# Cross-attention and mixture-of-experts layer: four DRAM sums for the expert rows in place of two

## The chip, the cores and the metric

One core of one Trainium2 chip runs the whole layer as one program. The metric is the device time of one execution in microseconds (us); of several runs the median is quoted. TensorE is called PE here, VectorE DVE, ScalarE ACT, GpSimd POOL, and SP is the engine that issues the plain DMA transfers. POOL issues the indirect transfers, whose row addresses come from an index tile.

## The reference, cut to what matters

There are 16 batches of 128 tokens, each token a row of 256 floats (1 KB).

```
x = x + xattn(layernorm(x), ctx)        # 16 heads, 4 key/value heads, width 128
x = x + moe(layernorm(x))
moe:  scores = softmax(x @ w_cls.T)     # 64 columns: 32 real experts, 32 empty ones
      idx    = top_k(scores + bias, 8)  # 8 of the 64 for every token
      w      = scores[idx] / sum * 1.5
      each real expert takes its first 128 tokens (in token order) and drops the rest
      y[e]   = (silu(rows @ gate[e]) * (rows @ up[e])) @ down[e]
      out[t] = (sum over its experts of w * y[e][t]) * (1 + weight on empty experts)
```

What matters below is the last line: the outputs of 32 experts, 128 rows each, have to be added up by token.

## The kernel before

**The attention stage** handles the batches in eight groups of two (`GS = 2`, `NG = 8`). Each group has eight slots, one for each key/value head and batch, and all engines walk the same list of slots (`slots`, L221). At slot 0 of the next group DVE adds the attention output to the input `xr` (L726) and leaves `x2`, which SP stores to DRAM (`residual`, L318 to L321). The group's routing follows in later slots; it leaves for every token and chosen expert a row of a DRAM table `expert_rows` (32 experts by 128 rows of 289 floats: the normalised token, its token number, its 32 expert weights). POOL scatters these rows with indirect transfers (L1019), 112 of them during the stage and the last group's 16 after it.

**The token sums.** Each of the `NACC = 2` DRAM arrays `token_sums` has a 1 KB row for every one of the 2048 tokens and 128 spare rows for empty table rows. The first holds `x2` itself, so that adding to it also adds the residual; the second starts at zero. Token `t * 128 + p` (batch t, place p) has row `t * 128 + p`, so a partition p of the view `acc_v` (L252) holds 16 rows that lie 128 KB apart, and a transfer between SBUF and a sum moves runs of 1 KB.

**The expert stage** runs over the 32 experts as a pipeline that each engine writes down once per step e (`expert` on each engine). SP loads expert e's 128 table rows into one of `NXE = 8` buffers `xe` (L347). In step e, in this order, PE transposes the rows of expert e+2 (L534), multiplies expert e+1 with its gate and up weights (L375), transposes the activation of e (L551) and multiplies expert e-1 with its down weights (L557). DVE forms the activation (L970), copies its transpose (L974) and scales the output by the token's weight into one of `NYS = 4` buffers `ysb` (L980). POOL then adds the 128 rows of `ysb` to a token sum with an indirect transfer that adds in DRAM (L1075, called an add below). Sum `e % 2` takes expert e. These steps were a hardware loop of eight steps with some written out ahead and behind.

The waits that order this stage:

- POOL starts add e when `ysb` is written and when the add before it **to the same sum** has landed (two adds to one row must not overlap). These are the two waits ahead of L1075.
- SP reloads an `xe` buffer, for expert e, when add e-8, which read its token numbers from that buffer, has landed (L347).
- DVE overwrites a `ysb` buffer, for expert e, when add e-4 has landed (ahead of L980).

**The end.** When all adds to a sum have landed, SP reads it back into SBUF in four chunks of four batches (L362), into the space of weights that are no longer needed; DVE adds the two sums chunk by chunk (L989), and SP stores each chunk to the output (L366).

**The start.** Right after the attention weights SP clears the whole table (L298), the spare rows of the first sum (L302) and the whole second sum (L303), then loads the context of group 1, ten experts' weights (L308, L310), the inputs of group 2 (L262, L265) and, when the attention weights are split into two halves, fourteen more experts' weights. All of SP's transfers stand in one queue and are issued in program order. POOL waits for the three clears once, at the first scatter. Later, SP's loop over groups stores `x2` (L320), loads the next `xr` (L321) and the inputs of the group after (L262, L265); LN1 of those inputs (L777) follows two slots on.

Of the kernel before, what the change touches and what calls it, by code (L numbers as in the profile page):

```python
# [58 lines left out]
NACC = 2  # L59
# [3 lines left out]
RESIDENT = 24  # L63

# [8 lines left out]
def xattn_moe_program(nc, x, ctx_in, mask, Wq, bq, Wk, bk, Wv, bv, Wo, qn_w, kn_w, w_cls, bias, w_gu, w_dn, out):  # L73
# [3 lines left out]
    with ExitStack() as stack:  # L77
# [95 lines left out]
        init_done, x2_stored, rows_out = sem("init_done"), sem("x2_stored"), sem("rows_out")  # L173
# [32 lines left out]
        summed = sem("summed")  # L206
# [26 lines left out]
        def expert_steps(eng, step):  # L233

            inside = lambda e: 0 <= e < E
            for e in range(-2, NXE):
                step(e // NXE, e % NXE, inside)
            with eng.Fori(1, E // NXE - 1) as j:
                for v in range(NXE):
                    step(j, v, lambda e: True)  # L240
            for e in range(E - NXE, E + 2):
                step(e // NXE, e % NXE, inside)
# [17 lines left out]
        def _(sp):  # L260
# [30 lines left out]
            for g in range(NKV):  # L291
# [810 lines left out]
```

## Time and profile before

| what | value |
|---|---|
| median of three runs | 618.96 us |
| the three runs | 617.64 to 619.83 us |
| span of the profiled execution, first to last instruction | 618.6 us |
| PE busy in that span | 488.7 us (79%) |
| POOL busy in that span | 396.1 us (64%) |
| attention stage | to about 507 us |
| expert stage, from the first add's issue to the last one's landing | 520 to 599 us |
| reading back, last additions, output | to 618.6 us |

The profile is one execution, and its rows come from that one alone. Its span lies 0.36 us below the median of the runs. A busy engine is not by itself what sets the time: the expert stage and the end are read from who waits for whom there.

### The profile page before, as it was taken

What the parts mean: (1) busy time and instruction counts of PE and PEld (TensorE: products, weight loads), DVE (VectorE), ACT (ScalarE), POOL (GpSimd) and SP (SyncE); (2) the same over time, 40 slices, a digit from 0 to 9 for tenths busy, and PEclk for the clock granted to TensorE, in tenths of its full rate; (3) what the DMA queues carried; (4) which work ended last, traced back from release to release, by engine and by line L of the source; (5) the groups of instructions that cost most, each with busy time, mean ns of one, the idle gap of its engine ahead of it and who ended that gap; (6) DMA issues with size and microseconds to landing.
All of it is one profiled execution on the core that took longest, in us unless ns stands there. A gap on an engine that the chain in (4) does not pass through costs nothing.

```text
span 618.6 us, 13701 instructions
## 1 busy us (share of the span) xinstructions
PE 488.7 (79%) x4203; PEld 414.3 (67%) x4203; DVE 424.5 (69%) x1443; ACT 382.4 (62%) x1348; POOL 396.1 (64%) x577
## 2 busy tenths in 40 slices
PE   3889999999989999999899899999762008777700
PEld 2677889988878887988788788878542006555500
DVE  4678888989878887997888798698673203333303
ACT  3588888988878877887788788778631003222200
POOL 1255555547885887688688858867857662666640
PEclk9989999999998998999999999999986557999965
DMA  6999093002100200110020001003401004767669
GB/s 181 347 308 361 24 311 99 19 3 80 34 9 2 75 6 0 34 42 7 0 62 21 0 11 32 7 2 115 136 1 29 6 7 94 119 109 120 95 121 330
DMA packets 56096, 51.93 MB, mean 84 GB/s; under 512 B 7746, under 2 KB 54505, under 8 KB 56052
## 3 DMA queue, kind: packets, MB, share of 16 engines
q1 hardware_dynamic: 45300, 45.04, 23.8%
q0 software_dynamic: 10752, 6.35, 7.4%
q8 instruction: 22, 0.36, 0.2%
q14 instruction: 22, 0.18, 0.1%
HBM read 33.74 MB, written 34.42 MB: 110 GB/s over the span
## 4 chain that ended last, share of the span: by engine, by line
POOL 30%; issue 19%; PE 14%; DVE 13%; DMA 12%; ACT 7%; SPq 3%; POOLq 1%; DVEq 0%
POOL expert_rows L1019 14%; DMA token_sums<-q_parts 8%; POOL prob L1058 8%; PE bank L375 8%; POOL norm L1031 5%; ACT prob L639 4%; DVE prob L918 3%; PE bank L481 2%; PE bank L519 2%; DVE nb L927 2%; POOL v_l L1038 1%; DMA arena<-token_sums 1%; DVE pT_l L889 1%; DMA q_parts<-expert_rows 1%; DMA arena<-L_xattn_Wq 1%
## 5 line engine op out<-in xcount | busy, mean ns | idle before, releaser
L1058 POOL TENSOR_SCALAR prob<-prob,rps 128x128 f32<-128x128 f32 x256 | 100.8, 394 | 80.2 <-DVE rps L956 63.2
L1019 POOL DMA_INDIRECT expert_rows<-sendbuf,slot_idx x112 | 114.1, 1019 | 34.6 <-issue 29.5
L639 ACT ACTIVATE prob<-prob,nb 128x128 f32<-128x128 f32 x256 | 99.2, 390 | 18.8 <-DVE nb L927 18.4
L375 PE MATMUL bank<-xT_h,arena 128*128 128x256 f16 x512 | 99.8, 283 | 3.1 <-DVE xT_l L753 3.1
L1031 POOL TENSOR_TENSOR norm<-norm_arg,mhalf 128x5 f32<-128x5 f32 x65 | 77.1, 1187 | 28.4 <-DVE norm_arg L903 23.4
L481 PE MATMUL bank<-wo_h,oT_h 128*128 128x256 f16 x256 | 70.2, 274 | 9.6 <-DVE oT_l L894 9.5
L519 PEld LDWEIGHTS bank<-ones,q_sq 128*128 128x128 f32 x512 | 67.6, 194 | 11.6 <-ACT q_sq L623 3.0
L1075 POOL DMA_INDIRECT token_sums<-q_parts x32 | 49.5, 1547 | 39.3 <-DVE q_parts L980 26.8
L918 DVE SCALAR_TENSOR_TENSOR prob<-bank,norm,mask_sb 128x128 f32<-128x128 f32 x256 | 71.6, 341 | 2.1 <-PE bank L375 2.1
L375 PE MATMUL bank<-xT_l,arena 128*128 128x256 f16 x256 | 72.3, 282 | 0.0
L481 PE MATMUL bank<-wo_h,oT_l 128*128 128x256 f16 x256 | 69.9, 273 | 0.0
L481 PE MATMUL bank<-wo_l,oT_h 128*128 128x256 f16 x256 | 69.9, 273 | 0.0
L519 PE MATMUL bank<-ones,q_sq 128*128 128x1 f32 x512 | 61.8, 242 | 2.0 <-ACT q_sq L623 2.0
L970 DVE TENSOR_TENSOR prob<-prob,bank 128x128 f32<-128x128 f32 x32 | 9.2, 288 | 77.3 <-ACT prob L673 77.3
L375 PEld LDWEIGHTS bank<-xT_h,arena 128*128 128x128 f16 x512 | 52.4, 102 | 11.8 <-DVE xT_l L753 4.8
L632 ACT ACTIVATE kn<-kv_sb,norm 128x128 f32<-128x128 f32 x64 | 26.1, 408 | 53.8 <-POOL norm L1031 53.4
L943 DVE SCALAR_TENSOR_TENSOR q_parts<-bank,bq_s,q_parts 128x256 f16<-128x256 f32 x128 | 55.3, 473 | 2.0 <-ACT q_sq L623 2.0
L375 PE MATMUL bank<-kT_h,q_parts 128*128 128x128 f16 x512 | 55.9, 225 | 0.0
L623 ACT ACTIVATE q_sq<-bank,bq_s 128x256 f32<-128x256 f32 x128 | 54.3, 487 | 0.0
L669 ACT COPY q_sq<-bank 128x256 f32<-128x256 f32 x32 | 11.9, 372 | 68.3 <-PE bank L534 68.1
L618 ACT ACTIVATE q_parts<-bank,bq_s 128x256 f16<-128x256 f32 x128 | 53.8, 476 | 0.0
L534 PE MATMUL bank<-ident,q_parts 128*128 128x128 f32 x64 | 13.9, 302 | 48.6 <-DMA q_parts<-expert_rows 48.5
(146 smaller groups left out, 1355.7 us busy)
## 6 DMA issues: line engine op xcount, KB each, us to landing
expert_rows<-empty_row SPq DMA_DIRECT2D x1, 4624.0 KB, 22.0
q_parts<-expert_rows SPq DMA_DIRECT2D x32, 144.5 KB, 2.4
arena<-token_sums SPq DMA_DIRECT2D x8, 512.0 KB, 8.1
arena<-L_ffn_w_gate_up SPq DMA_DIRECT2D x2, 1792.0 KB, 10.6
arena<-L_ffn_w_gate_up SPq DMA_DIRECT2D x2, 1280.0 KB, 12.7
token_sums<-zeros SPq DMA_DIRECT2D x1, 2176.0 KB, 14.8
xg<-x SPq DMA_DIRECT2D x8, 256.0 KB, 3.3
cg<-ctx SPq DMA_DIRECT2D x8, 256.0 KB, 2.8
```

Of the source, the lines that this page charges most:

```text
L375: mm = pe.matmul(out_ap, lhsT=w, rhs=m, start=(n == 0), stop=(n == len(terms) - 1))
L481: mm = pe.matmul(out_ps[:, b1 * H:(b1 + 1) * H], lhsT=o[:, h, :], rhs=w[:, g1 * HPG + h, :], start=(n == 0 and g1 == 0 and b1 == 0), stop= ...
L519: mm = pe.matmul(m1[:, col:col + 1], lhsT=q_sq[:, n, bb, :], rhs=ones[:, :], start=True, stop=True)
L618: ins = act_e.activation(qT_h[:, h, :], q_ps[rw % 2][:, n * GT:(n + 1) * GT], ACT.Identity, bias=bq_s[:, h:h + 1])
L623: ins = act_e.activation(q_sq[:, n, :, :].rearrange("p b t -> p (b t)"), q_ps[rw % 2][:, n * GT:(n + 1) * GT], ACT.Square, bias=bq_s[:, h: ...
L639: ins = act_e.activation(p_h, p_h, ACT.Exp, bias=nb[r % 2][:, h:h + 1], accum_out=psm[r % 2][:, h:h + 1])
L918: ins = dve.scalar_tensor_tensor(prob[r % 2][:, h, :], s_ps[:, h * P:(h + 1) * P], c_q, mask_sb[:, :], ALU.mult, ALU.add)
L943: ins = dve.scalar_tensor_tensor(qT_l[:, h, :], q_ps[rw % 2][:, n * GT:(n + 1) * GT], bq_s[:, h:h + 1], qT_h[:, h, :], ALU.add, ALU.subtract)
L1019: pool.indirect_dma_start(out=table, out_offset=bass.IndirectOffsetOnAxis(ap=idx[:, bb, k:k + 1], axis=0), in_=rows[:, bb, :], in_offset=N ...
L1031: pool.tensor_tensor(norm[:, (r + AHEAD_K - 1) % UPG, :], norm_arg[:, :], mhalf[:, :], ALU.pow).then_inc(norm_ready, 1)
L1058: ins = pool.tensor_scalar(prob[k][:, h, :], prob[k][:, h, :], rps[k][:, h:h + 1], P_SCALE, ALU.mult, ALU.mult)
L1075: pool.indirect_dma_start(out=accs[n % NACC], out_offset=bass.IndirectOffsetOnAxis(ap=xe[n][:, H:H + 1].bitcast(U32), axis=0), in_=ysb[n % ...
```

## The change

`NACC` goes from 2 to 4, and `ACC_OF` says which sum takes which expert: 0, 1, 2 in turn for the first 21 experts, then 1, 2, 3 in turn for experts 21 to 29, then 2 and 3, so that the last four experts go to 2, 3, 2, 3. So sum 0 takes its last row at expert 20, sum 1 at 27, sum 2 at 30 and sum 3 at 31. Token numbers become `p * 16 + t`: the 16 rows of a partition lie next to each other (16 KB), and a chunk of four batches is one run of 4 KB. The loops over the expert steps and SP's loop over groups are written out. SP clears the table after the inputs of group 2, ahead of the first expert weights, and clears the sums in the first four passes of its loop over groups, one sum each. After the expert stage it reads four sums instead of two, each when its last add has landed, and DVE adds three pairs instead of one.

```diff
-NACC = 2
+NACC = 4
 ACC_ROWS = T + CAP
...
+ACC_OF = [(e + 1) % 3 for e in range(21)] + [1, 2, 3, 1, 2, 3, 1, 2, 3, 2, 3]
...
         def expert_steps(eng, step):
 
-            inside = lambda e: 0 <= e < E
-            for e in range(-2, NXE):
-                step(e // NXE, e % NXE, inside)
-            with eng.Fori(1, E // NXE - 1) as j:
-                for v in range(NXE):
-                    step(j, v, lambda e: True)
-            for e in range(E - NXE, E + 2):
-                step(e // NXE, e % NXE, inside)
+            for e in range(-2, E + 2):
+                step(e, lambda k: 0 <= k < E)
+
+        def adds_through(e):
+
+            return 16 * sum(ACC_OF[k] == ACC_OF[e] for k in range(e + 1))
...
-        acc_v = [a.rearrange("(t p) d -> p t d", p=P) for a in accs]
+        acc_v = [a[0:T, :].rearrange("(p t) d -> p t d", p=P) for a in accs]
...
-        sum_a = arena[:, 0:B * H].rearrange("p (t d) -> p t d", d=H)
-        sum_b = arena[:, B * H:2 * B * H].rearrange("p (t d) -> p t d", d=H)
+        sums = [arena[:, n * B * H:(n + 1) * B * H].rearrange("p (t d) -> p t d", d=H) for n in range(NACC)]
...
             sp.wait_ge(consts, 2)
-            sp.dma_start(table.rearrange("(e p) w -> p e w", p=P),
-                         empty_row[:, :].rearrange("p (o w) -> p o w", o=1).to_broadcast([P, E, ROW])).then_inc(init_done, 16)
-            n_zero = ACC_ROWS // P
-            zero_v = zeros[:, :].rearrange("p (o w) -> p o w", o=1)
-            sp.dma_start(acc_v[0][:, B:, :], zero_v.to_broadcast([P, n_zero - B, H])).then_inc(init_done, 16)
-            sp.dma_start(acc_v[1], zero_v.to_broadcast([P, n_zero, H])).then_inc(init_done, 16)
+            def clear_table():
+                sp.dma_start(table.rearrange("(e p) w -> p e w", p=P),
+                             empty_row[:, :].rearrange("p (o w) -> p o w", o=1).to_broadcast([P, E, ROW])).then_inc(table_clear, 16)
+
+            def clear_sum(n):
+                if n > 0:
+                    zero_v = zeros[:, :].rearrange("p (o w) -> p o w", o=1)
+                    sp.dma_start(acc_v[n], zero_v.to_broadcast([P, B, H])).then_inc(sums_clear, 16)
+                sp.dma_start(accs[n][T:, :], zeros[:, :]).then_inc(sums_clear, 16)
...
             sp.wait_ge(cT_done, 1)
             load_ctx(1)
+            next_inputs(1)
+            clear_table()
             load_experts(STAGED, RESIDENT - STAGED, ld_w)
-            next_inputs(1)
             sp.wait_ge(w_low, len(PIECES))
             load_experts(0, STAGED, ld_w)
-            with sp.Fori(0, NG - 2 - 1) as m:
+            for m in range(NG - 3):
                 residual(m)
                 next_inputs(m + 2)
+                if m < NACC:
+                    clear_sum(m)
...
-            def load_rows(j, n):
-                if not isinstance(j, int) or j > 0:
-
-                    sp.wait_ge(added[n % NACC], 16 * (j * (NXE // NACC) - NXE // NACC + n // NACC + 1))
-                sp.dma_start(xe[n], table[bass.ds((j * NXE + n) * CAP, CAP), :]).then_inc(ld_xe[n], 16)
...
-            sp.wait_ge(y_done, E)
             sp.wait_ge(x2_stored, 16 * NG)
-            for n, dst in enumerate((sum_a, sum_b)):
-                sp.wait_ge(added[n], 16 * E // NACC)
+            for e in range(E):
+                if e >= NXE:
+                    sp.wait_ge(added[ACC_OF[e - NXE]], adds_through(e - NXE))
+                sp.dma_start(xe[e % NXE], table[e * CAP:(e + 1) * CAP, :]).then_inc(ld_xe[e % NXE], 16)
+
+            for n in range(NACC):
+
+                sp.wait_ge(y_done, -(-(n + 1) * B * H // EW))
+                sp.wait_ge(added[n], 16 * ACC_OF.count(n))
                 for c in range(CH):
                     t = slice(c * B // CH, (c + 1) * B // CH)
-                    sp.dma_start(dst[:, t, :], acc_v[n][:, t, :]).then_inc(ld_acc[n][c], 16)
+                    sp.dma_start(sums[n][:, t, :], acc_v[n][:, t, :]).then_inc(ld_acc[n][c], 16)
...
-                        dve.tensor_scalar(tokf[:, :], tokf[:, :], float(GT), None, ALU.add).then_inc(tok_step, 1)
+                        dve.tensor_scalar(tokf[:, :], tokf[:, :], float(GS), None, ALU.add).then_inc(tok_step, 1)
...
-                    wait(dve, added[(v - 5) % NACC], 16 * (j * (NXE // NACC) + (v - 5) // NACC + 1))
-                    dve.tensor_scalar(ysb[n % NYS], y_ps[(v - 1) % 2][:, 0:H],
-                                      xe[n][:, bass.ds(e + H, 1)], None, ALU.mult).then_inc(y_ready, 1)
+                    if e - 1 >= NYS:
+                        dve.wait_ge(added[ACC_OF[e - 1 - NYS]], adds_through(e - 1 - NYS))
+                    dve.tensor_scalar(ysb[n % NYS], y_ps[(e - 1) % 2][:, 0:H],
+                                      xe[n][:, H + e:H + e + 1], None, ALU.mult).then_inc(y_ready, 1)
...
-            for c in range(CH):
-                t = slice(c * B // CH, (c + 1) * B // CH)
-                dve.wait_ge(ld_acc[0][c], 16)
-                dve.wait_ge(ld_acc[1][c], 16)
-                dve.tensor_tensor(sum_a[:, t, :], sum_a[:, t, :], sum_b[:, t, :], ALU.add).then_inc(summed, 1)
+            for n in range(1, NACC):
+                for c in range(CH):
+                    t = slice(c * B // CH, (c + 1) * B // CH)
+                    dve.wait_ge(ld_acc[0][c], 16)
+                    dve.wait_ge(ld_acc[n][c], 16)
+                    if n > 1:
+                        dve.wait_ge(part_sum, (n - 2) * CH + c + 1)
+                    dve.tensor_tensor(sums[0][:, t, :], sums[0][:, t, :], sums[n][:, t, :],
+                                      ALU.add).then_inc(summed if n == NACC - 1 else part_sum, 1)
...
-            pool.iota(tokf[:, :], pattern=[[P, GS]], base=0, channel_multiplier=1,
+            pool.iota(tokf[:, :], pattern=[[1, GS]], base=0, channel_multiplier=B,
...
-                        pool.wait_ge(init_done, 48)
+                        pool.wait_ge(table_clear, 16)
...
+            pool.wait_ge(sums_clear, 16 * (2 * NACC - 1))
...
-                    wait_apart(pool, y_ready, j * NXE + v)
-
-                    wait_apart(pool, added[n % NACC], 16 * (j * (NXE // NACC) + (v - 1) // NACC))
-                    pool.indirect_dma_start(out=accs[n % NACC],
+                    n, a = (e - 1) % NXE, ACC_OF[e - 1]
+                    pool.wait_ge(y_ready, e)
+                    wait(pool, added[a], adds_through(e - 1) - 16)
+                    pool.indirect_dma_start(out=accs[a],
...
```

The steps of PE, ACT and DVE in the expert stage are otherwise the same, with the step's number in place of the loop's register.

## Rows read from the trace of the kernel before

**Rows 1.** The page, first part: busy time, share of the span, instructions.

```profile
PE 488.7 (79%) x4203; PEld 414.3 (67%) x4203; DVE 424.5 (69%) x1443; ACT 382.4 (62%) x1348; POOL 396.1 (64%) x577
```

**Rows 2.** Windows: stretch, length, busy PE, PEld, DVE, ACT, POOL, clock, DMA share, GB/s.

```profile
100.00:200.00 100.00, 97.72 (x933) 87.00 (x933) 88.03 (x316) 82.66 (x301) 65.76 (x110) 0.98 0.10 31
...
520.00:560.00 40.00, 31.07 (x155) 22.82 (x154) 15.35 (x51) 11.14 (x35) 24.89 (x17) 1.00 0.66 105
```

**Rows 3.** Chain that ended last, expert stage: start, length, what.

```profile
524.89 3.85 DMA token_sums<-q_parts
...
528.92 2.54 DMA q_parts<-expert_rows
...
531.59 0.43 PE bank L534 x2
...
533.87 0.49 DVE q_parts L980
...
535.10 4.02 DMA token_sums<-q_parts
...
539.98 3.81 DMA token_sums<-q_parts
```

**Rows 4.** Timeline of POOL, 518 to 600 us: the adds (32 rows).

```profile
520.37 1.56 POOL L1075 DMA_INDIRECT token_sums<-q_parts  x1 [11.84 <-DVE q_parts L980]
...
535.10 1.55 POOL L1075 DMA_INDIRECT token_sums<-q_parts  x1 [1.91 <-DVE q_parts L980]
...
593.95 1.55 POOL L1075 DMA_INDIRECT token_sums<-q_parts  x1 [1.21 <-DMA token_sums<-q_parts]
595.80 1.54 POOL L1075 DMA_INDIRECT token_sums<-q_parts  x1 [0.30 <-issue]
```

**Rows 5.** Timeline of DVE: the seventh of the 32 outputs scaled at L980.

```profile
531.17 0.48 DVE L980 TENSOR_SCALAR q_parts<-bank,q_parts 128x256 f32<-128x256 f32 x1
```

**Rows 6.** Waits, 516 to 600 us: total us, times, longest.

```profile
POOL token_sums L1075 <- DVE q_parts L980: 26.8, 13, 11.8
```

**Rows 7.** Landing times, lines L1075 (the adds) and L347 (the loads of rows).

```profile
DMA to landing us min/median/max: 3.6/3.8/4.7
...
DMA to landing us min/median/max: 2.1/2.4/3.6
```

**Rows 8.** DMA queues, 518 to 600 us: packets, MB, share of 16 engines.

```profile
q0 software_dynamic: 4608, 4.20, 44.6%
q1 hardware_dynamic: 3569, 3.67, 18.0%
```

**Rows 9.** Chain that ended last, the end; then line L366 (output stores).

```profile
597.79 0.39 SPq L362
...
604.37 8.52 DMA arena<-token_sums
...
612.99 1.22 DVE arena L989
...
DMA to landing us min/median/max: 4.0/4.1/4.4
```

**Rows 10.** GB/s in 40 slices: 600 to 612.5 us, then 15 to 18 us.

```profile
GB/s 269 328 285 298 325 328 380 383 383 383 383 383 364 357 351 347 344 351 351 341 354 347 341 354 357 341 351 341 354 347 347 347 354 341 351 351 347 374 393 380
...
GB/s 14 10 20 48 75 14 65 150 120 113 58 89 85 171 164 167 164 222 246 273 386 389 328 328 410 328 355 328 382 328 437 382 410 410 437 383 410 410 437 382
```

**Rows 11.** Timelines of SP and then DVE in the attention stage.

```profile
23.18 13.96 SPq L302 DMA_DIRECT2D token_sums<-zeros  x1
...
58.10 0.71 SPq L265 DMA_DIRECT2D cg<-ctx  x1
...
100.66 0.38 SPq L262 DMA_DIRECT2D xg<-x  x1
...
116.42 0.74 DVE L777 BATCH_NORM_STATS2 st<-xg 128x6 f32<-128x256 f32 x2
```

**Rows 12.** The page, DMA issues: KB each, us to landing.

```profile
expert_rows<-empty_row SPq DMA_DIRECT2D x1, 4624.0 KB, 22.0
```

More of the change, by code:

```diff
@@ L205, in xattn_moe_program @@
                              "y_ready"))
-        summed = sem("summed")
+        summed, part_sum = sem("summed"), sem("part_sum")
         passed = sem("passed")
@@ L365, in _ @@
                 sp.wait_ge(summed, c + 1)
-                sp.dma_start(out_v[:, t, :], sum_a[:, t, :]).then_inc(out_stored, 16)
+                sp.dma_start(out_v[:, t, :], sums[0][:, t, :]).then_inc(out_stored, 16)
             sp.wait_ge(out_stored, 16 * CH)
-            sp.wait_ge(init_done, 48)
         @block.tensor
@@ L524, in _, with expert @@
             slots(pe, slot)
-            def expert(j, v, has):
-                e = j * NXE + v
+            def expert(e, has):
                 if has(e + 2):
-                    n = (v + 2) % NXE
-                    pe.wait_ge(ld_xe[n], 16 * (j + (v + 2) // NXE + 1))
+                    n = (e + 2) % NXE
+                    pe.wait_ge(ld_xe[n], 16 * ((e + 2) // NXE + 1))
                     wait(pe, xeT_ready, e + 1)
                     for c in range(C):
-                        mm = pe.transpose(xe_ps[v % 2][:, c * P:(c + 1) * P], xe[n][:, c * P:(c + 1) * P], ident[:, :])
+                        mm = pe.transpose(xe_ps[e % 2][:, c * P:(c + 1) * P], xe[n][:, c * P:(c + 1) * P], ident[:, :])
                     mm.then_inc(xeT_done, 1)
                 if has(e + 1):
-                    k = (v + 1) % 2
+                    k = (e + 1) % 2
                     pe.wait_ge(xeT_ready, e + 2)
                     wait(pe, act_ready, e)
-                    if isinstance(j, int) and j < 0:
+                    if e + 1 == 0:
                         pe.wait_ge(ld_w, 16 * 2 * (C + 1))
                         pe.wait_ge(ld_wl, 16 * (C + 1))
+                    w0 = (e + 1) * EW
                     products(gu_ps[k][:, 0:2 * I],
-                             [(xeT[k][:, c, :], arena[:, bass.ds((e + 1) * EW + c * 2 * I, 2 * I)]) for c in range(C)]
+                             [(xeT[k][:, c, :], arena[:, w0 + c * 2 * I:w0 + (c + 1) * 2 * I]) for c in range(C)]
                              ).then_inc(gu_done, 1)
@@ L550, in expert @@
                     wait(pe, aT_ready, e - 1)
[L551 removed]
+                    pe.transpose(aT_ps[e % 2][:, 0:P], act[e % 2], ident[:, :]).then_inc(aT_done, 1)
                 if has(e - 1):
[L554 removed]
+                    k = (e - 1) % 2
                     pe.wait_ge(aT_ready, e)
                     wait(pe, y_ready, e - 2)
[L557 removed]
+                    pe.matmul(y_ps[k][:, 0:H], lhsT=aT[k], rhs=arena[:, (e - 1) * EW + C * 2 * I:e * EW],
                               start=True, stop=True).then_inc(y_done, 1)
@@ L662, in _, with expert @@
             act_e.activation(k_sq[:, 0:1], k_sq[:, 0:1], ACT.Silu)
-            def expert(j, v, has):
-                e = j * NXE + v
+            def expert(e, has):
                 if has(e + 2):
@@ L962, in _, with expert @@
             slots(dve, slot)
-            def expert(j, v, has):
-                e = j * NXE + v
+            def expert(e, has):
                 if has(e + 1):
-                    k = (v + 1) % 2
+                    k = (e + 1) % 2
                     dve.wait_ge(silu_done, e + 2)
@@ L1067, in _, with expert @@
             pool.wait_ge(x2_stored, 16 * NG)
-            def expert(j, v, has):
-                if has(j * NXE + v - 1):
-                    n = (v - 1) % NXE
-                    wait_apart(pool, y_ready, j * NXE + v)
-                    wait_apart(pool, added[n % NACC], 16 * (j * (NXE // NACC) + (v - 1) // NACC))
-                    pool.indirect_dma_start(out=accs[n % NACC],
+            pool.wait_ge(sums_clear, 16 * (2 * NACC - 1))
+            def expert(e, has):
+                if has(e - 1):
+                    n, a = (e - 1) % NXE, ACC_OF[e - 1]
+                    pool.wait_ge(y_ready, e)
+                    wait(pool, added[a], adds_through(e - 1) - 16)
+                    pool.indirect_dma_start(out=accs[a],
                                             out_offset=bass.IndirectOffsetOnAxis(ap=xe[n][:, H:H + 1].bitcast(U32), axis=0),
                                             in_=ysb[n % NYS], in_offset=None, bounds_check=ACC_ROWS - 1,
-                                            oob_is_err=True, compute_op=ALU.add).then_inc(added[n % NACC], 16)
+                                            oob_is_err=True, compute_op=ALU.add).then_inc(added[a], 16)
             expert_steps(pool, expert)
```

18 lines of the change are left out of this document (5 added, 13 removed).

## The prediction

> **What bounds the kernel now.** I read the page first and then left it. Busy shares say little: PE is busy for 79% of the span [rows 1], but that is the attention stage, which the change hardly touches. The windows show two different kernels: from 100 to 200 us PE works for 97.72 of 100 us and the DMA engines are 10% busy; from 520 to 560 us PE works for 31.07 of 40 and the DMA share is 0.66 [rows 2]. So the expert stage is not bound by PE. The chain of waits in that stage is a row of adds, each begun after the landing of the one two before it [rows 3].
>
> The timeline of POOL gives the pace. Even adds start at 520.37 (add 0) and 593.95 (add 30): 73.58 us for 15 steps, 4.905 us for a pair [rows 4]. The second of a pair follows 1.85 us behind the first (595.80 less 593.95): 1.55 of POOL and 0.30 of issue. Add 6 starts at 535.10 and lands 4.02 later, at 539.12; add 8 starts at 539.98 [rows 3]. So 0.86 us pass from a landing to the next add on that sum, and the mean landing time of the even adds is 4.905 - 0.86 = 4.05 us, within the 3.6 to 4.7 of all adds [rows 7].
>
> The list of waits says otherwise: 26.8 us of POOL's idle time are put down to DVE's L980 [rows 6]. That should not be taken at its word. Output 6 was written at 531.17 + 0.48 = 531.65 [rows 5], yet add 6, which needs it, started at 535.10 with L980 named as releaser [rows 4]. It waited for add 4 to land.
>
> **A second loop lies just beneath.** Row loads wait for adds too: buffer e is refilled when add e-8 has landed, and PE meets the rows of e+2 before it multiplies e-1. So the output of e waits for the rows of e+3, and these for add e-5. The chain shows one such loop: add 2 starts at 524.89 and lands 3.85 later; the load of expert 10 starts at 528.92 and takes 2.54; PE begins it at 531.59; the scaled output of expert 7 is there at 533.87 + 0.49 = 534.36; the next add of POOL starts at 535.10, 0.74 later, the same lag as any output needs [rows 3]. That makes 10.21 us for five experts with a landing of 3.85, of which 6.36 is not the landing. With the mean landing of 4.05 it is 10.41, or 2.08 per expert. Today it is hidden, as a pair costs 4.905, or 2.45 per expert.
>
> **The change, part by part.**
>
> *Third sum.* By the sums alone an expert costs (4.05 + 0.86) / 3 = 1.64 us. That is below POOL's 1.85, and both are below the 2.08 of the second loop, so that loop is what is late next. Adds then come as four steps of 1.85 and one longer one, 10.41 in all. Add 25 starts five loops after 520.37, at 572.4; add 28 three POOL steps later, at 578.0. The last four share two sums, so add 30 waits for add 28: 578.0 + 4.91 = 582.9, and it lands at 586.9. Before, it landed at 593.95 + 3.77, so at about 597.7, when SP starts to read back [rows 9]. Gain: 10.8 us. Bounds: with landings of 3.6 and loads of 2.1 [rows 7] the loop is 9.5 and POOL's 1.85 all but binds; with 4.7 and 3.0 (loads go up to 3.6) it is 11.5, and add 30 lands at 594.1, a gain of only 3.6.
>
> *Four sums to read.* Sums 0 and 1, 4.19 MB, are now read while adds still run. They stand in SP's queue behind the load for expert 31, which waits for add 23: 520.37 + 4 x 10.41 + 3 x 1.85 + 4.05 = 571.6. So no row load is queued behind them, and what they can slow is the last eight adds, through the same DMA engines. The queue of the adds held the engines for 44.6% of 82 us with 4608 packets, 36 transfers of 128 rows [rows 8]: 1.02 us each. From 571.6 to 586.9 there are 15.3 us, of which eight adds take 8.2. The reads need 12.0 us at the 350 GB/s of today's read-back, or 11.0 at 383, the mean of the last 20 slices from 15 to 18 us, when the query weights with their 2 KB runs come in [rows 10]. Thus 3.9 to 4.9 us of reading are left when add 30 lands.
>
> *Longer runs.* Sums 2 and 3 are again 4.19 MB at the end, now in runs of 4 KB. No row has such runs; the nearest, 2 KB, gives 11.0 us against 12.0, and I take no more than that as the gain; nothing is the other bound.
>
> *The end in sum.* Before, 597.7 to 604.37 + 8.52 = 612.9, so 15.2 us, from add 30's landing to the last chunk's [rows 9], of which 12.0 was data and 3.2 start-up. After: leftover 3.9 to 4.9 and 11.0 to 12.0 of data in a queue already running, 14.9 to 16.9; or, if the adds' engine time overlaps with reads and nothing is left over, 11.0 + 3.2 = 14.2. I take 15.5. The last 5.7 us (last addition 1.22, output store landing in 4.1 [rows 9]) stay.
>
> *A rule against the new layout.* The query weights are read with 8 KB between rows and go at 383 GB/s [rows 10]; a new sum has 16 KB between partitions, so by rows nothing is lost. The Trainium skill, DMA: Bandwidth & Descriptors, section Latency and other measured facts, says that copies whose per-partition row pitch is a large power of two slow down: 207 GB/s at 512 KiB, 103 at 4 MiB. By its 207 the last 4.19 MB would take about 20 us in place of 11 (an estimate from that page). No run here shows such a pitch; it is a rival below.
>
> *More additions.* DVE adds twelve chunks of 1.22 us where it added four [rows 9]. The four for sum 1 run before sum 2 has landed, the four for sum 2 while sum 3 comes in at 1.4 us a chunk (11.0 / 8). Cost zero; without that cover, up to 8 x 1.22 = 9.8 us.
>
> *Clears moved.* Three sums, 2.1 MB each, go behind the group inputs of passes two to four of SP's loop, whose first pass issues its inputs at 100.66 us [rows 11] (it clears spare rows only). A pass is one group, some 51 us (from there to the stage's end near 507, by eight). SP took 13.96 us over such a clear when its queue was full [rows 11], and the engines are 10% busy in this stage [rows 2]. Queued behind a clear are the store of `x2`, the residual input and the inputs of the next pass, which come most of a pass later; POOL's scatters share the engines but POOL does not wait for them. Cost zero; if the cover were gone, at most 3 x 14 us. The table, 22.0 us at worst [rows 12], now starts near 58.1 us, after the inputs of group 2 [rows 11], with 9.4 MB of weights behind it (27 us at 350 GB/s): all through by about 107 us. The inputs of group 3, issued at 100.66, may land some us late, but LN1 uses them at 116.42 [rows 11]. Zero again, and no gain at the start, since no engine waited there for what the clears held up. POOL's new wait for the clears is met by about 310 us, long before the first add. The written-out loops drop a few register instructions of 0.03 to 0.06 us; zero within +-1 us in all.
>
> Sum against the profile: 586.9 + 15.5 + 5.7 = 608.1 on a span of 618.6, whose median lies 0.36 higher: **608.5 us**, 10.5 less than now.
>
> **The rivals.**
>
> *POOL's pace.* The second loop runs in 9.5 us and does not bind: add 28 starts at 520.37 + 28 x 1.85 = 572.2, add 30 lands at 572.2 + 4.9 + 4.05 = 581.1, and the leftover reads grow by the time saved in part: 17 + 5.7, about 604. Against it stands the median landing of 3.8 with median load of 2.4. Chance 0.10.
>
> *Not the sums at all.* If the list of waits were right, the outputs of DVE would hold the adds and a third sum would change nothing in the pace. The reads would mostly fit into the last eight adds: about 618. Against it: output 6 above. Chance 0.07.
>
> *The layout.* Runs that lie a power of two apart fall on the same part of DRAM and the last 4.19 MB go at half speed: 11 to 12 us more, about 620. For it there is no row; against it the 383 GB/s. The Trainium skill's page named above is the source of this mechanism. Chance 0.04.
>
> *Slower: adds bound by the engines, not by latency.* If a landing grows with the adds in flight, three in place of two make 4.05 x 3 / 2 = 6.1 us. The loop is then 12.46, add 30 starts at 595.1 and lands at 601.2, and with 15.2 + 5.7 behind it and 0.36 the time is 622.5. It decides from a mean landing of 5.6 us on: 520.37 + 6 x (5.6 + 6.36) + 5.6 = 597.7, today's landing. For it: a DMA share of 0.66 [rows 2]. Against it: an add holds an engine for 1.02 of its 4.05 us. Chance 0.07.
>
> **How the numbers follow.** The forecast has the remaining 0.72. The range goes from 602 (POOL's pace with 14.2 at the end: 581.1 + 14.2 + 5.7 + 0.36 = 601.4, rounded inward) to 615 (add 30 lands at 594.1, 15.2 behind it: 615.4). It leaves out the last three rivals and the far ends of the bounds, about 2 in 10. A measurement of this kernel can tell 0.3%, or 1.9 us, from no change. Faster: 0.72 + 0.10 = 0.82. Within: the pace unchanged and the layout, 0.11. Slower: 0.07.
>
> **What would show it.** In the new profile adds should come in fives, four gaps of 1.85 and one of 2.5 to 3.5, with PE waiting for row loads before the longer one; add 30 should start near 583 and the reads of sum 0 should be issued near 572; landings should stay below 5 us before that and may reach 6 after. The attention stage should end where it did, near 507. I am wrong if gaps of about 3 us follow every second or third add, if landings rise above 5.6 throughout, if the last two sums take over 16 us, or if DVE or PE waits for an input in the first 300 us.

## The result, and the profile after

The changed kernel takes 615.58 us (median of 18 runs, 610.8 to 619.32), the kernel before took 619.75 beside it (18 runs, 617.64 to 622.8). The ratio is 0.9931, with an interval of 0.9912 to 0.9951: faster by 0.7%, some 4.2 us, where 10.5 were forecast. The median lies 0.6 us above the range. The profiled execution of the changed kernel took 616.16 us, on a span of 614.3.

The first part of the page (busy time, share of the span, instructions) and the windows (columns as in rows 2):

```profile
PE 488.2 (79%) x4203; PEld 412.6 (67%) x4203; DVE 434.2 (71%) x1451; ACT 382.2 (62%) x1348; POOL 396.3 (65%) x577
```

```profile
100.00:200.00 100.00, 97.66 (x928) 86.78 (x926) 87.53 (x309) 82.40 (x301) 66.08 (x110) 0.98 0.23 73
520.00:560.00 40.00, 35.75 (x183) 26.43 (x182) 17.71 (x60) 13.03 (x41) 29.56 (x20) 1.00 0.74 123
572.00:586.00 14.00, 6.67 (x31) 4.49 (x30) 4.77 (x15) 1.58 (x5) 7.40 (x5) 0.90 0.87 211
600.00:606.00 6.00, 0.00 (x0) 0.00 (x0) 4.89 (x5) 0.00 (x0) 0.00 (x0) 0.50 1.02 416
```

The busy shares tell nothing again: DVE has 9.7 us more, its eight new additions, and the rest is as in [rows 1]. The windows tell it by stage. The attention stage takes the clears for nothing: the DMA share goes from 0.10 to 0.23 and PE stays at 97.7 of 100 us [rows 2]. From 520 to 560 us POOL issues 20 adds where it issued 17. But from 572 to 586 it works on 5 in 14 us, while the DMA engines move 211 GB/s. The timeline of POOL shows where that stretch begins:

```profile
522.22 1.57 POOL L1074 DMA_INDIRECT token_sums<-q_parts  x1 [11.72 <-DVE q_parts L975]
...
529.65 1.55 POOL L1074 DMA_INDIRECT token_sums<-q_parts  x1 [0.30 <-issue]
531.85 1.54 POOL L1074 DMA_INDIRECT token_sums<-q_parts  x1 [0.65 <-DMA token_sums<-q_parts]
...
542.11 1.55 POOL L1074 DMA_INDIRECT token_sums<-q_parts  x1 [0.85 <-DMA token_sums<-q_parts]
...
571.68 1.54 POOL L1074 DMA_INDIRECT token_sums<-q_parts  x1 [0.69 <-DMA token_sums<-q_parts]
573.63 1.55 POOL L1074 DMA_INDIRECT token_sums<-q_parts  x1 [0.41 <-DMA token_sums<-q_parts]
575.49 1.54 POOL L1074 DMA_INDIRECT token_sums<-q_parts  x1 [0.30 <-issue]
582.13 1.55 POOL L1074 DMA_INDIRECT token_sums<-q_parts  x1 [5.10 <-DVE q_parts L975]
584.18 1.54 POOL L1074 DMA_INDIRECT token_sums<-q_parts  x1 [0.51 <-DVE q_parts L975]
586.68 1.55 POOL L1074 DMA_INDIRECT token_sums<-q_parts  x1 [0.96 <-DMA token_sums<-q_parts]
593.51 1.55 POOL L1074 DMA_INDIRECT token_sums<-q_parts  x1 [5.27 <-DMA token_sums<-q_parts]
```

Adds 0, 4, 5, 10 and then 25 to 31. Up to add 25 the pace is the forecast's: fives, 9.63 and 10.26 us for the first two and 49.46 / 5 = 9.89 on average, where pairs of 4.905 made 12.3 for five [rows 4]. The longer step is shorter than forecast (2.2 to 2.4 us up to add 25, not 2.5 to 3.5), and some fives have two or three of 2.0 to 2.2 in its place. Then add 28 comes 6.64 us after add 27, and add 31 comes 6.83 after add 30. The landing times of the adds (line L1074, to be read beside [rows 7]) and the chain that ended last name the reason:

```profile
DMA to landing us min/median/max: 3.7/3.9/9.7
```

```profile
569.45 3.92 DMA token_sums<-q_parts
...
573.63 9.73 DMA token_sums<-q_parts
...
584.18 8.51 DMA token_sums<-q_parts
...
593.51 6.00 DMA token_sums<-q_parts
...
599.57 5.21 DMA arena<-token_sums
```

Adds 0 to 24 land in 3.7 to 4.5 us, the next seven in 9.6, 9.7, 8.7, 3.7, 8.5, 7.8 and 6.0. As in [rows 6], a releaser misleads here: add 28 is put down to an output of DVE. The timeline of DVE shows two outputs ahead of it:

```profile
577.02 0.47 DVE L975 TENSOR_SCALAR q_parts<-bank,q_parts 128x256 f32<-128x256 f32 x1
...
581.41 0.48 DVE L975 TENSOR_SCALAR q_parts<-bank,q_parts 128x256 f32<-128x256 f32 x1 [2.90 <-DMA token_sums<-q_parts]
```

The first is output 28 and is written at 577.49, 4.6 us before add 28 starts. What add 28 waited for is add 25 on the same sum: 571.68 + 9.6 = 581.3, and 0.86 later, as before the change, POOL starts. The second is output 29, late for the same landing, since its buffer is that of output 25. The timeline of SP shows what began just then:

```profile
561.55 10.26 SPq L351 DMA_DIRECT2D q_parts<-expert_rows  x6
571.91 29.40 SPq L359 DMA_DIRECT2D arena<-token_sums  x16
```

From 571.91 on the sums are read, as forecast (572). The windows say when reads really ran:

```profile
578.00:581.00 3.00, 1.12 (x5) 0.44 (x3) 0.49 (x2) 0.00 (x0) 0.00 (x0) 1.00 1.06 315
...
582.00:584.00 2.00, 0.70 (x2) 0.30 (x2) 0.58 (x2) 0.00 (x0) 1.55 (x1) 0.82 0.37 77
584.00:586.00 2.00, 0.00 (x0) 0.00 (x0) 0.48 (x1) 0.00 (x0) 1.54 (x1) 0.50 0.82 104
586.00:590.00 4.00, 0.00 (x0) 0.00 (x0) 1.22 (x1) 0.00 (x0) 1.55 (x1) 0.50 0.97 319
```

Sum 0 comes in up to 582 or so. Sum 1 has to wait for add 27, which lands at 575.49 + 8.7 = 584.2. In between little moves. Add 28 starts in that gap and lands at 585.8, before the reads are at speed again (104 GB/s from 584 to 586): it is the one of the last seven that takes 3.7 us.

### The profile page after: what moved, and what is told of

It reads as the page before. It is cut to its first block, busy times and chain, and to the rows that moved or that the text cites. A ratio compares the mean times of both kernels' runs of the same rounds, so it can differ in the third digit from the quotient of the medians.

```text
span 614.3 us, 13423 instructions
## 1 busy us (share of the span) xinstructions
PE 488.2 (79%) x4203; PEld 412.6 (67%) x4203; DVE 434.2 (71%) x1451; ACT 382.2 (62%) x1348; POOL 396.3 (65%) x577
## 4 chain that ended last, share of the span: by engine, by line
POOL 30%; issue 19%; PE 15%; DVE 13%; DMA 12%; ACT 7%; SPq 2%; POOLq 1%; DVEq 0%
POOL expert_rows L1018 14%; POOL prob L1057 8%; PE bank L371 8%; DMA token_sums<-q_parts 8%; POOL norm L1030 5%; ACT prob L635 4%; PE bank L477 3%; DVE prob L913 2%; PE bank L515 2%; DMA q_parts<-expert_rows 2%; POOL v_l L1037 2%; DVE nb L922 1%; DMA arena<-L_xattn_Wq 1%; DVE pT_l L884 1%; DVE oT_l L889 1%
## 5 line engine op out<-in xcount | busy, mean ns | idle before, releaser
L515 PEld LDWEIGHTS bank<-ones,q_sq 128*128 128x128 f32 x512 | 68.2, 195 | 11.5 <-ACT q_sq L619 3.0
L1074 POOL DMA_INDIRECT token_sums<-q_parts x32 | 49.5, 1547 | 35.1 <-DVE q_parts L975 17.3
L371 PE MATMUL bank<-kT_h,q_parts 128*128 128x128 f16 x512 | 54.6, 222 | 0.0
L889 DVE SCALAR_TENSOR_TENSOR oT_l<-bank,oT_h 128x512 f16<-128x512 f32 x64 | 44.0, 687 | 11.8 <-ACT oT_h L641 11.2
L371 PE MATMUL bank<-arena,cT_h 128*128 128x256 f16 x256 | 46.8, 278 | 4.1 <-DVE lg L785 1.2
```

Source lines behind the costliest of these rows:

```text
L371: mm = pe.matmul(out_ap, lhsT=w, rhs=m, start=(n == 0), stop=(n == len(terms) - 1))
L515: mm = pe.matmul(m1[:, col:col + 1], lhsT=q_sq[:, n, bb, :], rhs=ones[:, :], start=True, stop=True)
L889: dve.scalar_tensor_tensor(oT_l[:, :, :].rearrange(flat), oT_ps[:, :], PV_DOWN, oT_h[:, :, :].rearrange(flat), ALU.mult, ALU.subtract).the ...
```

## The experiments

Ratios are to the kernel before on the same chip; two kernels ran once, beside it, and have none. The theory: **plain reads that run beside the adds stretch their landings**, and the fourth sum with its early reads gives back half of what three sums gain.

**Reads after all adds.** SP waits for every sum before it reads any.

```diff
+            for n in range(NACC):
+                sp.wait_ge(added[n], 16 * ACC_OF.count(n))
             for n in range(NACC):
```

> The changed kernel, but no sum is read back before the last add has landed. Theory (reads starve adds: an add in flight beside the 2 MB read of a finished sum lands only when most of that read is through): all 32 adds land within 3.6 to 5 us, the gap between adds stays near 1.97 us to the end, add 31 starts about 62 us after add 0 (71 in the changed kernel); all 8.4 MB are then read at the end, some 21 us at 400 GB/s, so the span is 616 to 619, no better than the changed kernel. Rival (the last four experts on two sums are what is slow): adds 28 to 31 keep gaps of 2 to 7 us and add 31 still starts about 70 us after add 0.

618.0 us, ratio 0.9977 [0.9955, 0.9998]. Landings of the adds:

```profile
DMA to landing us min/median/max: 3.6/3.8/4.8
```

No add lands late (the trace has no landing for the ten adds to sum 1; the other 22 stay within 4.8 us), and add 31 starts 63.25 us after add 0 instead of 71.29. So the theory holds and the rival, that the last four adds share two sums, does not. The time is still not better, as all 8.4 MB are now read at the end: reading early is worth 2 to 3 us net.

**The same reads from elsewhere.** The early reads take as many bytes from the context input.

```diff
-                    sp.dma_start(sums[n][:, t, :], acc_v[n][:, t, :]).then_inc(ld_acc[n][c], 16)
+                    src = acc_v[n] if n > 1 else ctx_in.rearrange("b s d -> (b s) d").rearrange("(p t) d -> p t d", p=P)
+                    sp.dma_start(sums[n][:, t, :], src[:, t, :]).then_inc(ld_acc[n][c], 16)
```

> The changed kernel, but in place of sums 0 and 1 the same amount of the context input is read at the same moments into the same places, so the output lacks what those two sums hold. Theory (any 2 MB of reads in SP's queue hold the adds back at the DMA engines): landings beside them reach 8 to 10 us as in the changed kernel, and add 31 starts 69 to 73 us after add 0. Rival (reads and adds meet in the DRAM that holds the sums): with the context's rows the landings stay below 6 us and add 31 starts 63 to 66 us after add 0.

613.97 us, one run. Landings of the adds:

```profile
DMA to landing us min/median/max: 3.7/3.9/8.8
```

Add 31 starts 70.19 us after add 0. So the theory holds: it is not that the reads touch the sums themselves, reads of another tensor do it too.

**The old order of tokens**, in 1 KB runs, with all the rest of the change.

```diff
-        acc_v = [a[0:T, :].rearrange("(p t) d -> p t d", p=P) for a in accs]
+        acc_v = [a[0:T, :].rearrange("(t p) d -> p t d", p=P) for a in accs]
```

(with the steps of the token numbers on POOL and DVE to match)

> The changed kernel with the old token order, so that sums are read, stored and cleared in runs of 1 KB. Theory (the amount of reading starves the adds): landings beside the reads of sums 0 and 1 still reach 8 to 10 us, the time is within 2 us of the changed kernel, a little above it for the shorter runs. Rival (the 4 KB runs do it, as one run holds a DMA engine four times as long): no landing above 6 us, add 31 starts 63 to 65 us after add 0 and the time falls to 608 to 611.

614.91 us, ratio 0.9923 [0.9892, 0.9954]: no slower than the whole change. The longest landing is 7.5 us, between the two expectations. The adds take 68.23 us from the first to the last, against 71.29 after and 61.32 with three sums and no early reads (below), so in these profiles the length of the runs has a part of some 3 us in a stretch of 10. The window of the read-back, near the end:

```profile
600.00:606.00 6.00, 0.00 (x0) 0.00 (x0) 4.88 (x5) 0.00 (x0) 0.00 (x0) 0.50 1.10 350
```

350 GB/s against 416 after: the longer runs do read faster, and the adds, stretched more, take it back.

**The order of tokens alone**, on the kernel before (two sums, cleared at the start).

```diff
-        acc_v = [a.rearrange("(t p) d -> p t d", p=P) for a in accs]
+        acc_v = [a[0:T, :].rearrange("(p t) d -> p t d", p=P) for a in accs]
...
-                        dve.tensor_scalar(tokf[:, :], tokf[:, :], float(GT), None, ALU.add).then_inc(tok_step, 1)
+                        dve.tensor_scalar(tokf[:, :], tokf[:, :], float(GS), None, ALU.add).then_inc(tok_step, 1)
...
-            pool.iota(tokf[:, :], pattern=[[P, GS]], base=0, channel_multiplier=1,
+            pool.iota(tokf[:, :], pattern=[[1, GS]], base=0, channel_multiplier=B,
```

> The kernel before with the new token order alone: two sums, clears at the start. Theory: the adds keep their pace of 4.9 us for two, the read-back of two sums in 4 KB runs takes 1 to 2 us less than 15.2, and the time is 1 to 2 us below that of the kernel before. Rival (the order of the tokens itself speeds the adds or slows them, by where their rows lie): the pair takes less than 4.7 or more than 5.1 us, and the time moves by over 3 us. The first add should start near 520.4 us if the later start of the changed kernel's adds, 522.2, comes from the moved clears, and anywhere if it is chance.

618.85 us, ratio 0.9969 [0.9942, 0.9996]. Adds still come in pairs of 4.86 us. By the ratio the order brings about 2 us by itself (0.2 to 3.6 by the interval). In the profile it lies at the end: 21.2 us from the start of add 31, where the kernel before takes 618.6 - 595.8 = 22.8.

**Three sums, no fourth.**

```diff
-NACC = 4
+NACC = 3
-ACC_OF = [(e + 1) % 3 for e in range(21)] + [1, 2, 3, 1, 2, 3, 1, 2, 3, 2, 3]
+ACC_OF = [(e + 1) % 3 for e in range(32)]
```

> The changed kernel with three sums in rotation to the end and no fourth, so nothing is read before add 29 has landed. Theory (reads starve adds): only the last two adds can be slowed, the gap stays near 1.97 us, add 31 starts 61 to 63 us after add 0, and three sums, 6.3 MB, are read at the end: span 608 to 611. Rival (adds slow down for their own number, not for the reads): landings grow in the last third all the same, add 31 starts 66 us or more after add 0, span 614 or more.

610.6 us, ratio 0.9841 [0.9806, 0.9876]: 5 us better than the whole change, with a piece of it left out. Timeline of POOL, the first and the last two adds:

```profile
521.60 1.57 POOL L1074 DMA_INDIRECT token_sums<-q_parts  x1 [11.60 <-DVE q_parts L975]
...
581.06 1.55 POOL L1074 DMA_INDIRECT token_sums<-q_parts  x1 [0.30 <-issue]
582.92 1.54 POOL L1074 DMA_INDIRECT token_sums<-q_parts  x1 [0.30 <-issue]
```

Add 31 starts 61.32 us after add 0. Only it runs beside reads for the whole of its landing, and it alone lands late, in 9.3 us; no add waits behind it. The theory holds.

**The reads paced.** The chunks of sums 0 and 1 are let go one by one, as adds 23, 25, 26, 27, then 28, 29, 30, 30 land.

```diff
                 for c in range(CH):
+                    if n < 2:
+                        gate = ((23, 25, 26, 27), (28, 29, 30, 30))[n][c]
+                        sp.wait_ge(added[ACC_OF[gate]], adds_through(gate))
                     t = slice(c * B // CH, (c + 1) * B // CH)
```

> The changed kernel with the reads of sums 0 and 1 spread out: each 512 KB chunk of them waits for one more add to land (adds 23, 25, 26, 27 for sum 0; 28, 29, 30, 30 for sum 1), so that no 2 MB stand in the queue at once. Theory (a burst of reads holds back the adds in flight until it is through): landings stay at or below 6 us, add 31 starts 64 to 66 us after add 0 (71.3 in the changed kernel), the span is 606 to 610. Rival (the DMA engines are simply full in the last eight adds, however the reads are spread): landings still reach 8 us or more, add 31 starts 68 us or more after add 0, span 612 or more.

615.47 us, ratio 0.9924 [0.99, 0.9948]. Landings go up to 7.9 us, and add 31 starts 67.42 us after add 0: both lie between the two expectations, and neither holds. The adds gain 3.9 us on the whole change, the end loses as much, as DVE has ten additions left in one row (12.7 us). Spreading the reads takes some 4 of the 10 us off the stretch and doesn't undo it.

**How much reading does it.** Three sums, and unused reads of the context of 512 KB, 1 MB and 2 MB behind row loads 17, 23 and 29.

```diff
+                for k in range({17: 1, 23: 2, 29: 4}.get(e, 0)):
+                    dst = (wo_h, wo_l)[k // 2][:, k % 2 * 8:k % 2 * 8 + 8, :].rearrange("p h n -> p (h n)").bitcast(F32)
+                    src = ctx_in.rearrange("b s d -> (b s) d").rearrange("(p t) d -> p t d", p=P)[:, 4 * k:4 * k + 4, :]
+                    sp.dma_start(dst.rearrange("p (t d) -> p t d", d=H), src).then_inc(probed, 16)
...
+            sp.wait_ge(probed, 16 * 7)
```

> The kernel with three sums, plus reads that nothing uses, of the context into weight space that is free by then: 512 KB behind the load for expert 17 (issued when add 9 has landed), 1 MB behind that for expert 23 (add 15), 2 MB behind that for expert 29 (add 21). Theory (reads go ahead of adds for as long as they last): the longest landing beside each grows with the bytes, by the time that they take at 410 GB/s: 1.3 us, 2.6 us and 5.1 us on top of 4, so about 5.3, 6.6 and 9. Rival (adds and reads share the engines evenly, so an add of 1.02 us of engine time waits for about as much of reading): about 5 us beside each, whatever the bytes.

625.24 us, one run; the row loads stand behind these reads in SP's queue, so the time says nothing of the stretch alone. The timeline of SP shows when the first of them is issued; the second fence is the landing of the add at 542.47, just ahead of it, and the third that of the add at 556.61, just ahead of the second read:

```profile
543.28 0.43 SPq L355 DMA_DIRECT2D wo_h<-ctx  x1
...
557.15 0.92 SPq L355 DMA_DIRECT2D wo_h<-ctx  x2
```

```profile
DMA to landing us min/median/max: 6.4/6.4/6.4
```

```profile
DMA to landing us min/median/max: 8.8/8.8/8.8
```

Beside 2 MB the longest is 8.0. Neither expectation holds. 512 KB take 1.3 us at 416 GB/s and cost the add about 2.5; 1 MB take 2.5 and cost 4.9; 2 MB cost no more. So an add does not simply wait for the time that the bytes of a read take. Nor does the price grow with them for ever.

**Thin additions.** Each of the twelve final additions takes 64 of 256 columns.

```diff
-                    dve.tensor_tensor(sums[0][:, t, :], sums[0][:, t, :], sums[n][:, t, :],
+                    dve.tensor_tensor(sums[0][:, t, 0:64], sums[0][:, t, 0:64], sums[n][:, t, 0:64],
```

> The changed kernel, but the last additions of DVE cover 64 of each 256 columns, so three quarters of those additions are left out and the rest is read and stored as before. Theory (after the last chunk has come in, DVE still has four chunks of 1.25 us to add, so its work is on the path): the end comes about 3 us earlier, span 610 to 612 for the same last landing, one addition taking about 0.4 us. Rival (the reads set the end, as forecast, and only the last chunk's addition is on the path): under 1.2 us less from the last add's landing to the end.

613.66 us, ratio 0.9877 [0.9826, 0.9929]. From the landing of add 31 to the end it takes 15.0 us, against 614.3 - 599.5 = 14.8 after. So the rival holds: the additions are not what the end waits for. In both profiles the DMA engines are full from 600 to 610 us (shares of 0.97 to 1.09 in windows of 1 and 2 us), and the output stores, which start earlier with thin additions, land in 4.7 us instead of 3.9. The ratio is 0.0054 lower than the whole change's, some 3 us, but the two intervals overlap, so the times do not tell it from none.

**All clears at the start**, where the kernel before has its own, with the rest of the change.

```diff
+            clear_table()
+            for n in range(NACC):
+                clear_sum(n)
...
-            clear_table()
...
-                if m < NACC:
-                    clear_sum(m)
```

> The changed kernel with all clears back at the start, behind the first residual input, 11.5 MB in place of the 7.0 MB there before. Theory (moving the clears is worth nothing, and the start of the adds near 522 us in the changed kernel, against 520.4 before, is chance from the granted clock between 20 and 50 us): the first add starts between 519 and 523 us and the median is within 2 us of the changed kernel. Rival (the missing transfers in the first 60 us, or the clears later, cost the changed kernel 2 us): the first add starts near 520 us and the median is 2 us lower. Third possibility: the longer queue delays the inputs of groups 1 and 2, and the first add starts after 524 us.

620.64 us, ratio 1.0009 [0.9984, 1.0034]; the first add starts at 526.03. The waits from 40 to 90 us hold an entry that neither the kernel before nor the one after has:

```profile
PE bank L420 <- DMA cg<-ctx: 6.4, 1, 6.4
```

The context of group 1, issued at 57.03 us, stands behind 11.5 MB of clears. So theory and rival both fail and the third possibility holds: the 7 MB of clears in the kernel before hold up nobody, the 11.5 MB of four sums do. Without the move the extra sums would have cost about 5 us more (1.0009 against 0.9931).

**More row buffers.** Three sums, and twelve buffers for expert rows in place of eight; the four output buffers go into a weight tile of the attention stage that is free by then.

```diff
...
-        NXE, NYS = 8, 4
+        NXE, NYS = 12, 4
...
-        ysb = [spare[:, NXE * ROW + n * H:NXE * ROW + (n + 1) * H] for n in range(NYS)]
+        ysb = [wo_h[:, 2 * n:2 * n + 2, :].rearrange("p h n -> p (h n)").bitcast(F32) for n in range(NYS)]
```

> The kernel with three sums and twelve row buffers in place of eight (the four output buffers move into the space of the output weights). Theory (adds come in fives because the load for expert e+3 waits for add e-5 in a loop of 10 us; with twelve buffers it waits for add e-9): the longer gap after every fifth add goes, gaps are 1.85 us nearly throughout, add 31 starts 57.4 to 59 us after add 0 (61.3 with eight), the median is 2 to 4 us below three sums with eight, 606 to 609. Rival (the longer gaps come from adds that land late, with three sums the landing and 0.86 us more): they stay, add 31 starts 61 us or more after add 0, and the time does not move.

605.75 us, ratio 0.9782 [0.9758, 0.9807]: the fastest of all. Timeline of POOL, adds 0, 4, 5 and 31:

```profile
519.19 1.57 POOL L1074 DMA_INDIRECT token_sums<-wo_h,q_parts  x1 [11.54 <-DVE wo_h L975]
...
526.63 1.55 POOL L1074 DMA_INDIRECT token_sums<-wo_h,q_parts  x1 [0.30 <-DVE wo_h L975]
528.49 1.54 POOL L1074 DMA_INDIRECT token_sums<-wo_h,q_parts  x1 [0.30 <-issue]
...
577.27 1.55 POOL L1074 DMA_INDIRECT token_sums<-wo_h,q_parts  x1 [0.30 <-issue]
```

The gap after each fifth add is gone: 58.08 us for 31 steps, 1.87 each, is POOL's own pace.

**Twelve buffers and two sums.** The same kernel with the sums of before.

```diff
-NACC = 3
-ACC_OF = [(e + 1) % 3 for e in range(32)]
+NACC = 2
+ACC_OF = [e % 2 for e in range(32)]
```

> The kernel with twelve row buffers but two sums in turn, as before the change; moved clears, written-out loops and the new token order stay. Theory (with two sums the landing of the add before on the same sum sets the pace, and the loop through the row buffers lies beneath it): pairs of adds still take 4.8 to 5.0 us, add 31 starts 73 to 76 us after add 0, and the median is 617 to 620, as for the new token order alone. Rival (the row buffers were the bound all along, or the written-out loops are worth something): pairs take under 4.6 us, add 31 starts under 70 us after add 0, and the time falls below 614.

618.96 us, ratio 0.9972 [0.9956, 0.9988]. Pairs take (592.14 - 520.40) / 15 = 4.78 us. That is no more than the order of tokens alone brings (0.9969), so the buffers, the moved clears and the written-out loops, all in this kernel too, together add nothing to it that the ratios show: the loop through the buffers lies beneath the pace of the pairs, and shows only when a third sum lifts that.

## Why the forecast came out too fast

*The pace before, and "Third sum": right.* The landing of the add before on the same sum held POOL. A third sum took that away, and the loop of five through the row buffers was late next. It was mis-sized a little: 9.89 us, not 10.41, near the lower bound of 9.5. With three sums in flight adds landed in 3.7 to 4.5 us, no slower than before, and add 25 came 49.46 us after the first instead of 52.05. More buffers remove that loop; two sums hide it.

*"Four sums to read": the step that failed.* The reads were priced by what engine time they and the adds leave each other: in 15.3 us eight adds take 8.2, and of 11 to 12 us of reading 3.9 to 4.9 are left over [rows 8]. The adds were given their engine time as if it came at once, and their landings beside reads no price. (The 1.02 us of one add is misread too: 4.20 MB in that row are 32 adds of 128 KB, so one takes 44.6% of 82 us / 32 = 1.14, and eight take 9.1, which makes the leftover 0.9 us longer.) This counts throughput, while the last adds are a chain of latencies: each of the last four waits for the landing of another. The rows had only landings without reads beside them [rows 7], and the prediction let that latency stand, but for the remark that landings "may reach 6". They reached 9.7. From the start of add 25 to that of add 31 it took 21.83 us instead of 12.33, a loss of 9.50.

The sum with the measured terms, on the forecast's 608.1 for the span: + 1.85 for a later first add (522.22 for 520.37), - 2.59 for the shorter fives, + 9.50 for the last six steps, and - 2.55 for the end, which took 614.3 - 593.51 = 20.8 us from the start of add 31, where 608.1 - 584.75 = 23.35 were forecast. That makes 614.3, the span. To its own time the execution had 1.86 us more, not 0.36: in the 21 runs of the kernel before that stand beside the first experiments the time lies 1.67 to 1.81 us above the span too, and the 0.36 set the span of a slower execution beside the median of three others.

*"Longer runs": right, under-sized. "The end in sum": shorter, in part for another reason.* 4 KB runs came in at 416 GB/s, so 4.19 MB take 10.1 us; I had taken 383 for want of a row. And no leftover was there: DVE began its last addition for sum 1 at 594.43, add 30 landed at 594.5, where 3.9 to 4.9 us of reading were forecast to be left. The stretched adds themselves had given the reads that time, so not all of the 2.55 us is a gain of the longer runs. The rival of the layout fell with it: the page DMA: Bandwidth & Descriptors of the Trainium skill, section Latency and other measured facts, tells of slow copies at row pitches that are large powers of two, from 512 KiB on. At the 16 KB of this kernel the read-back is faster than before, 416 GB/s against 350.

*"More additions" and "Clears moved": zero held*, the former as far as the profile of the thin additions shows. The 13.96 us of the second's bound were misread: that row is the 128 KB of spare rows of the first sum, issued right behind the table, and not a clear of 2.1 MB. That no engine waited at the start for what the clears held up was true of 7 MB of them; with 11.5 MB there, a context load waits.

*The rivals.* POOL's pace was reached only with more row buffers. The pace stayed tied to the sums, and with them gone as a limit to the row buffers, so the reading by the list of waits is out. The rival on the slower side had the adds hold each other up by their number; with three in flight they did not. What did hold them up were reads, in the last stage alone. That is the same kind of price, a landing that grows with the load, in the place where I had looked at engine shares.

*What stays open* is why a read stretches an add. Two readings remain. One is that the packets of both take turns on the same engines. The Trainium skill, DMA: Bandwidth & Descriptors, section Issuing engines are not separate DMA queues, says that transfers of SP and GpSimd run on the same 16 engines and interleave; the experiment with another source fits that (8.8 us). The DMA queues of the changed kernel speak for it too. First the adds' queue from 522 to 571.9 us, then both queues beside the reads, from 572 to 582 (packets, MB, share of the 16 engines):

```profile
q0 software_dynamic: 3479, 3.17, 55.6%
```

```profile
q1 hardware_dynamic: 697, 2.18, 71.3%
q0 software_dynamic: 448, 0.41, 26.9%
```

An add is 4608 / 32 = 144 packets [rows 8]. So the first row is 24.2 adds at 1.15 us of engine time each, and the last is 3.1 adds at 0.86: beside reads the packets of an add do not take longer, but the reads, with the last row load, hold the engines for 71.3% of the time.

The other reading is that memory answers later under load, and that an add, which reads before it writes, pays twice. The Trainium skill, DMA: Bandwidth & Descriptors, section Latency and other measured facts, gives 0.2 us on average and 2 at high load for an access to that memory; no run here shows this latency by itself. The packet times above speak against it, but no run changes one without the other, and neither reading has been made to give the probe's prices, which grow up to 1 MB and then no more.

## What to carry to other kernels

Transfers that accumulate and wait for each other are a chain of latencies: what runs beside them is priced by how far it lengthens a landing, not by the share of the engines that is free. Before more sums, look for the loop that lies just beneath; here four more row buffers gained 3.7 us behind a third sum (0.9782 against 0.9841) and nothing that the ratios show with two. A part that only serves to start something earlier needs a measurement of its own: the fourth sum cost 5 us more than its early reads gave.

## What the hardware showed unexpectedly

In the changed kernel an add of 128 rows lands in 3.7 to 4.5 us with one or two others in flight, and in 6.0 to 9.7 beside the reads of the sums, add 28 in their gap aside; with another tensor read in place of two sums, up to 8.8. Where no such reads run, the longest landing of any run is 5.4 us (more row buffers). Runs of 4 KB came in at 416 GB/s, runs of 1 KB at 350.

The granted clock of the same PE instructions differs between these profiled executions near the start. Windows of four us, of the kernel before and then of the kernel after (columns as in rows 2):

```profile
20.00:24.00 4.00, 2.52 (x12) 1.74 (x11) 2.98 (x10) 2.91 (x9) 1.60 (x2) 1.00 1.08 358
24.00:28.00 4.00, 4.00 (x21) 3.06 (x21) 2.74 (x9) 3.16 (x11) 1.56 (x3) 1.00 1.10 352
```

```profile
20.00:24.00 4.00, 1.71 (x13) 1.35 (x12) 2.91 (x8) 2.76 (x9) 1.60 (x2) 0.94 1.07 358
24.00:28.00 4.00, 4.00 (x20) 3.05 (x21) 2.92 (x11) 3.44 (x11) 1.70 (x3) 0.50 1.10 347
```

PE was busy for 1.71 of 4 us ahead of the fall and for 2.52 where there was none; then the clock stood at 0.50, which is 1.2 GHz, while PE had work all the time. The other nine kernels with the clears moved started their first add between 519.19 and 521.60 us, at 520.42 on average, where the kernel before has 520.37. So the 1.85 us of a later first add belong, at least for the most part, to that execution and not to the change. That the clock makes the difference is likely but not shown: one of the nine had a mean clock of 0.72 over 20 to 50 us, less than the 0.77 of the changed kernel, and started at 521.60. Whether the moved clears have a part in the clock stays open. The three kernels with their clears at the start (before, the order of tokens alone, all clears at the start) show 0.94 over 20 to 50 us; of the ten with the clears moved two show 0.94 and eight 0.72 to 0.83.
